# Up-sampling of the small map for the core's own 14 rows, in place of a map of 96 rows

**Profile.** How to read it: one execution, slowest core, us unless ns; L and a number is a source line. 1 busy time by engine, 2 the same in 40 slices (tenths; PEclk the granted TensorE clock), 3 DMA queues, 4 the chain that set the end, 5 groups by cost and what they waited for, 6 DMA issues and landing times.

```text
span 1279.4 us, 36305 instructions; the slowest of 8 cores (1265.3 to 1279.4 us)
## 1 busy us (share of the span) xinstructions
PE 1129.0 (88%) x15964; PEld 975.9 (76%) x15964; DVE 819.9 (64%) x1355; ACT 434.4 (34%) x851; POOL 457.2 (36%) x413
## 2 busy tenths in 40 slices
PE   0886999999979999999999997699678999999997
PEld 0653888888868888888888884355378999999996
DVE  6855899999951111113333338844559999999996
ACT  1444777777652000002000001000045555555542
POOL 1346564111006000001000006835237777777751
PEclk9997999999979999999999997788888999999998
DMA  9489687877541000000000000000000000000000
GB/s 240 97 171 209 125 153 159 152 149 151 122 154 34 2 3 3 3 3 2 3 3 3 3 3 1 1 1 1 0 1 1 1 2 1 7 1 2 7 1 7
DMA packets 60708, 63.27 MB, mean 49 GB/s; under 512 B 15527, under 2 KB 56337, under 8 KB 60039
## 3 DMA queue, kind: packets, MB, share of 16 engines
q1 hardware_dynamic: 53015, 56.57, 21.1%
q10 hardware_dynamic: 7040, 3.02, 1.2%
q0 software_dynamic: 496, 1.35, 0.5%
HBM read 50.24 MB, written 10.69 MB: 48 GB/s over the span
## 4 chain that ended last, share of the span: by engine, by line
PE 73%; DVE 12%; issue 5%; POOL 3%; DMA 3%; DVEq 2%; SPq 1%; ACT 1%; POOLq 0%; ACTq 0%
PE ps L1301 26%; PE ps L1420 14%; PE ps L1337 7%; PE ps L1405 6%; PE ps L1238 4%; DVE pad L1629 4%; PE ps L1225 3%; PE ps L1153 3%; POOL work L707 2%; PE ps L1213 2%; DVE work L1575 2%; PE ps L1370 2%; PE ps L1268 2%; DVE pad L1570 1%; DMA XG<-in_x 1%
## 5 line engine op out<-in xcount | busy, mean ns | idle before, releaser
L1301 PE MATMUL ps<-pad,w1T 128*64 128x96 f32 x6840 | 327.0, 249 | 34.0 <-DVE pad L1629 33.9
L1301 PEld LDWEIGHTS ps<-pad,w1T 128*64 128x64 f32 x6840 | 291.2, 137 | 68.8 <-DVE pad L1629 67.0
L1629 DVE SCALAR_TENSOR_TENSOR pad<-ps,pad 128x96 f32<-128x96 f32 x190 | 48.9, 257 | 285.1 <-PE ps L1301 285.1
L1420 PE MATMUL ps<-Fwin,pad 128*128 128x176 f32 x1296 | 218.9, 315 | 8.2 <-issue 6.5
L1420 PEld LDWEIGHTS ps<-Fwin,pad 128*128 128x128 f32 x1296 | 194.9, 191 | 10.3 <-issue 8.1
L791 POOL TENSOR_TENSOR pad<-pad 128x768 f32<-128x768 f32 x108 | 160.0, 1482 | 86.4 <-PE ps L1405 64.6
L707 POOL TENSOR_TENSOR work<-pad 128x392 f32<-128x392 f32 (+1 forms) x52 | 72.4, 1423 | 195.3 <-DVE pad L1505 195.3
L1058 ACT ACTIVATE pad<-ps 128x384 f32<-128x384 f32 x216 | 94.4, 489 | 87.3 <-PE ps L1405 87.0
L823 ACT ACTIVATE tiny<-tiny 128x1 f32<-128x1 f32 x4 | 0.8, 203 | 331.0 <-DVE tiny L1496 331.0
L1405 PE MATMUL ps<-cst,pad 128*128 128x128 f32 x693 | 98.0, 277 | 6.3 <-DVE pad L1804 4.4
L1570 DVE TENSOR_REDUCE pad<-ps 128x8 f32<-128x968 f32 x72 | 83.6, 1162 | 18.6 <-PE ps L1213 18.6
(11 more groups left out here) (224 smaller groups left out, 1622.1 us busy)
## 6 DMA issues: line engine op xcount, KB each, us to landing
pad<-qparts SPq DMA_DIRECT2D x72, 192.0 KB, 5.2
pad<-values SPq DMA_DIRECT2D x132, 64.3 KB
XG<-in_x SPq DMA_DIRECT2D x4, 1152.0 KB, 13.4
qparts<-work SPq DMA_DIRECT2D x12, 384.0 KB, 6.7
XG<-in_x SPq DMA_DIRECT2D x12, 384.0 KB, 4.2
work<-in_L_conv_feat_s SPq DMA_DIRECT2D x1, 4096.0 KB
work<-kparts SPq DMA_DIRECT2D x36, 96.0 KB, 6.0
qparts<-work SPq DMA_DIRECT2D x12, 192.0 KB, 3.7
```

What stands on the lines that cost most here:

```text
L1301: m = mm(ps[o, bank, 0:W], w1T[:, t, o], rows[:, src, t:t + W], start=False, stop=(t == 8))
L1420: i = mm(ps[:, 3 * (c % 2) + j // 2, 256 * (j % 2):256 * (j % 2) + WINS * CPG], PTS[(2 * c + j // 3) % 4][0:WK, 128 * (j % 3):128 * (j % 3 ...
L1629: V.scalar_tensor_tensor(out=rw, in0=ps[:, bank, 0:W].unsqueeze(1), scalar=0.0, in1=rw, op0=ALU.max, op1=ALU.add).then_inc(S["row_new"], 1)
```

**Old kernel.**

| | us |
|---|---|
| median of 3 runs | 1271.72 |
| lowest and highest run | 1266.65, 1273.37 |
| profiled execution, span of the slowest core (core 1) | 1279.4 |
| spans of the 8 cores in it | 1265.3 to 1279.4 |
| PE busy (TensorE matmul) | 1129.0 (88%) |
| DVE busy (VectorE) | 819.9 (64%) |
| POOL busy (GpSimd) | 457.2 (36%) |
| ACT busy (ScalarE) | 434.4 (34%) |

**Reference program.**

```python
x = x + _L2_conv_ref(_gn(x), w, b)          # layer 2: 3x3 convolution, 128 to 128 channels
# layer 3, with feat_l = _gn(x)
feat_up = jax.image.resize(feat_s, (B, C, 96, 96), method='bilinear')
xg = feat_l * (1.0 + atten)                  # atten: from the mean of each channel over the map
feat_arm = einsum('bchw,oc->bohw', xg, w_fsm)
cat = concatenate([feat_arm, feat_up * 2.0], axis=1)
off_feat = einsum('bchw,oc->bohw', cat, w_off)
om = _conv3x3(off_feat, w_cm, b_cm)          # offsets and mask of the deformable convolution
out = _deform_conv_v2(feat_up, off_y, off_x, mask, w_dcn, b_dcn)
return relu(out) + feat_arm
```

**Patch.**

`upsample_own` copies six rows of the 32x32 product, at a position that is read from a second word of the input `first`, and enlarges these six rows to the core's own 14 rows, straight into `Yo`. The 32x32 product gets a copy of its first row above it and of its last row below it. The map `Y` and its border are gone, and so is the copy from it to `Yo`. Both positions are read from memory before the up-sampling, instead of one after it. The small buffers move to other places in `work`.

```diff
-        first_sb = sb("first_sb", [1, 1], mybir.dt.int32)
+        first_sb = sb("first_sb", [1, 2], mybir.dt.int32)
...
+        ysG = work[:, oY:oY + (FH + 2) * FH]
+        ys = small(FH + 2, FH)
+        yn = small(OWN // 3 + 2, FH)
+        yd = small(OWN // 3 + 1, FH)
+        yr = small(WIN, FH)
+        cd = small(WIN, FH - 1)
...
-            def upsample(src, diff, dst):
-
-                V.tensor_tensor(diff[:, 0:FH - 1], src[:, 1:FH], src[:, 0:FH - 1], ALU.subtract)
-                V.tensor_copy(dst[:, 1:3 * FH:3], src)
-                V.tensor_copy(dst[:, 0:1], src[:, 0:1])
-                V.tensor_copy(dst[:, 3 * FH - 1:3 * FH], src[:, FH - 1:FH])
+            first_own = v.value_load(first_sb[0:1, 0:1], min_val=0, max_val=(CORES - 1) * OWN * W)
+            first_node = v.value_load(first_sb[0:1, 1:2], min_val=0, max_val=(CORES - 1) * OWN // 3 * FH)
+
+
+            def upsample_own():
+
+                n = OWN // 3 + 2
+                v.wait_ge(S["y_ev"], 1)
+                V.tensor_copy(ys[:, 0:1], ys[:, 1:2])
+                V.tensor_copy(ys[:, FH + 1:FH + 2], ys[:, FH:FH + 1])
+                v.drain()
+                V.tensor_copy(yn.rearrange("p a b -> p (a b)"), ysG[:, bass.ds(first_node, n * FH)])
+                v.drain()
+                V.tensor_tensor(yd, yn[:, 1:n], yn[:, 0:n - 1], ALU.subtract)
+                V.tensor_copy(yr[:, 2:WIN:3], yn[:, 1:n - 1])
                 v.drain()
                 for k in (1, 2):
-                    V.scalar_tensor_tensor(out=dst[:, 1 + k:3 * FH - 1:3], in0=diff[:, 0:FH - 1],
-                                           scalar=k * third, in1=src[:, 0:FH - 1], op0=ALU.mult, op1=ALU.add)
-                v.drain()
-            v.wait_ge(S["y_ev"], 1)
-            upsample(ys, yd, yr)
-            upsample(yr.rearrange("p a b -> p b a"), cd.rearrange("p a b -> p b a"),
-                     Y.rearrange("p a b -> p b a"))
+                    V.scalar_tensor_tensor(out=yr[:, k - 1:WIN:3], in0=yd, scalar=k * third, in1=yn[:, 0:n - 1],
+                                           op0=ALU.mult, op1=ALU.add)
+                v.drain()
+                V.tensor_tensor(cd, yr[:, :, 1:FH], yr[:, :, 0:FH - 1], ALU.subtract)
+                V.tensor_copy(Yor[:, :, 1:3 * FH:3], yr)
+                V.tensor_copy(Yor[:, :, 0:1], yr[:, :, 0:1])
+                V.tensor_copy(Yor[:, :, 3 * FH - 1:3 * FH], yr[:, :, FH - 1:FH])
+                v.drain()
+                for k in (1, 2):
+                    V.scalar_tensor_tensor(out=Yor[:, :, 1 + k:3 * FH - 1:3], in0=cd, scalar=k * third,
+                                           in1=yr[:, :, 0:FH - 1], op0=ALU.mult, op1=ALU.add)
+                v.drain()
+            upsample_own()
...
-            V.memset(YG[:, 0:W], 0.0)
-
-            first_own = v.value_load(first_sb[0:1, 0:1], min_val=0, max_val=(CORES - 1) * OWN * W)
...
-                V.memset(YG[:, W + PIX:], 0.0)
...
-            V.tensor_copy(Yo[:], YG[:, bass.ds(first_own, WIN * W)])
```

More of the change, by code:

```diff
@@ L276, in build_program, with small @@
         rows3 = [[m.rearrange("p (a w) -> p a w", w=PW) for m in b] for b in reversed(rows3)]
[L278 to L282, removed]
         Xo = work[:, 0:WIN * W]
         Yo = work[:, WIN * W:2 * WIN * W]
-        Y = YG[:, W:W + PIX].rearrange("p (h w) -> p h w", w=W)
+        Yor = Yo.rearrange("p (h w) -> p h w", w=W)
+        oY = 3 * WIN * W
+        def small(rows_, cols_):
+            v = work[:, ao[1]:ao[1] + rows_ * cols_].rearrange("p (h w) -> p h w", w=cols_)
+            ao[1] += rows_ * cols_
+            return v
+        ao[1] = oY
+        ysG = work[:, oY:oY + (FH + 2) * FH]
[4 more added lines that the diff above has]
+        cd = small(WIN, FH - 1)
         xg = work[:, 2 * WIN * W:3 * WIN * W]
@@ L983, in _ @@
             for hh in range(2):
-                i = nc.scalar.activation(ys[:, 16 * hh:16 * hh + 16, :].rearrange("p a b -> p (a b)"),
+                i = nc.scalar.activation(ys[:, 1 + 16 * hh:1 + 16 * hh + 16, :].rearrange("p a b -> p (a b)"),
                                          ps[:, 5 + hh, :], ACT.Copy, scale=2.0)
@@ L1868 @@
     consts = nc.dram_tensor("in_consts", (C, sum(CWIDTH.values())), F32, kind="ExternalInput").ap()
-    first = nc.dram_tensor("in_first", (1, 1), mybir.dt.int32, kind="ExternalInput").ap()
+    first = nc.dram_tensor("in_first", (1, 2), mybir.dt.int32, kind="ExternalInput").ap()
     out = nc.dram_tensor("out_0_dram", (1, C, OWN, W), F32, kind="ExternalOutput").ap()
@@ L1884 @@
         maps.append({**arrays, "in_consts": np.ascontiguousarray(np.concatenate([made[n] for n in CONSTS], axis=1)),
-                     "in_first": np.array([[core * OWN * W]], np.int32)})
+                     "in_first": np.array([[core * OWN * W, core * (OWN // 3) * FH]], np.int32)})
     r = run_bass_kernel_spmd(nc, maps, core_ids=list(range(CORES)))
```

**After the run.** Run time went down by 1.3%.

| | before | after |
|---|---|---|
| median, us | 1270.65 (4 runs, 1266.65 to 1273.37) | 1253.88 (4 runs, 1248.61 to 1256.55) |
| ratio, with 95% interval | | 0.9874 (0.9844 to 0.9905) |
| profiled execution, slowest core, us | 1279.4 (core 1) | 1254.7 (core 7) |
| spans of the 8 cores in it, us | 1265.3 to 1279.4 | 1245.2 to 1254.7 |
| mean granted TensorE clock of the cores | 0.952 to 0.962 | 0.964 to 0.971 |

The kernel is faster by 1.26%, which is 16.8 us by the medians. The prediction was 1257.5 us with a range of 1251 to 1264.5; the time lies in it. The traced execution of the kernel before is none of its four timed ones: its span of 1279.4 us lies above all of them (1266.65 to 1273.37), while the traced execution after is one of the four (1256.55 us).

The account below looks back on a forecast made before the run. The prediction took layer 2 as bound by TensorE except at its start, where GpSimd's maps held it up. Ending the stage at 889.4 us instead of 904.7 gains 15.3 us, less 1 us; it forecast 1257.5 us, range 1251 to 1264.5.

Parts of the forecast that it names:

- TensorE runs the 288 records without a gap: Layer 2's convolution: all 288 matmul records, 42 of them before the old restart, run unbroken, still starting at 783.7 us.
- long VectorE operations hold GpSimd's maps up: Start of layer 2: three GpSimd row maps took 24.20 us beside VectorE's up-sampling, against 3.66 us for four afterwards.
- is itself off the path: Start of layer 2: VectorE is not on the path, so removing its work frees GpSimd and thereby releases TensorE.
- whether the addition would be late after the change: Layer 2: up-sampling ends near 790 us, before TensorE's first block, so the first addition to x is not late.
- the short up-sampling takes 5 to 7 us: VectorE's whole up-sampling after the change; largest passes have 434 elements in place of 2976, about 0.9 us each.
- the stage ends 15.3 us earlier: Layer 2's convolution on TensorE ends at 889.4 us in place of 904.7.
- less 1 us for slowed maps and a lower clock: Layer 2: 1 us off the gain for maps still slowed a little and a possibly lower clock in an unbroken stretch.
- the pace of before, 0.358 us per record: Layer 2: pace without some eleven low-clock records after the restart, applied to 279 records after the first nine.
- a lower clock in an unbroken stretch is the way to the other side: Layer 2: clock low for four tenths of records, stage ends at 910.3 us, time 1277 us; slower given 0.02.
- the copy to the own rows is worth nothing: VectorE's copy to the own rows ran while it waited for the sigmoid, so removing it gains nothing.
- the deformable part only shifts: The deformable part behind layer 2's convolution only shifts in time.

**Why the prediction was right, and where it was not.**

The main cause: before the change VectorE made the whole 96x96 map ahead of its first addition to x, and this held TensorE up inside the convolution of layer 2. TensorE idled 12.7 us there (3.15 and 9.54 us) and then ran about 11 matmul records at the low level of its clock. After the change it runs all 288 records in one piece of 95.85 us. The changed kernel takes 0.9874 of the time, 16.8 us less by the medians. With a delay of 19.42 us of other VectorE work put back behind the short up-sampling, the median span of the cores was 1264.25 us, against 1264.05 for the kernel before and 1247.35 for the changed one on the same chip. With GpSimd's maps made late in the changed kernel instead, it was 1266.6 us. So each of the two waits, VectorE's addition and GpSimd's maps, makes the gap by itself, and the up-sampling held up both. With all 96 rows kept but made in pieces behind the additions, the gap was gone too and the ratio to the kernel before was 0.9899 (0.9807 to 0.9992). So it was the place of the work that cost the time; doing less of it is one way to clear the place. Whether less work gains anything more is open, since this kernel and the changed one were not run on one chip.

Point by point:

- That TensorE runs the 288 records without a gap: right. The chain has no entry between the first record and the last, and the stage's start did not move (783.43 us against 783.73).
- That long VectorE operations hold GpSimd's maps up: right as far as it goes. Eight maps took 33.57 us before and 10.32 after, and beside one-input statistics four took 3.67 us, their usual time. The Trainium skill, "SBUF — State Buffer", section "Who interferes with whom", says that a VectorE instruction with two inputs in on-chip memory contends with a GpSimd instruction that reads it, and one with a single input outside the two-port modes does not; the traces agree, with 12.42 us for one map beside the last two two-input passes of 2976 elements and 0.92 us for one beside the statistics, which have one input.
- That VectorE "is itself off the path", so that freeing GpSimd releases TensorE: this step failed. VectorE held a wait of its own, for the first addition, that ended at 817.25 us, 3.5 us behind the maps at 813.78. With VectorE late and the maps at their usual pace (3.67 us for four), TensorE idled 15.97 us for the addition and the whole gain was gone. With the maps made first and the full up-sampling behind them, the first eight maps took 9.64 us and TensorE idled 18.81 us for the addition in their place; the ratio was 1.0043 (1.0011 to 1.0074), though the up-sampling also started some 6 us later there. The number still came out, because the change removes both waits: VectorE is free for the addition at 792 us, before TensorE's first block ends at 794. That part of the forecast was sound, since it asked whether the addition would be late after the change; that the reading of before missed the second wait did no harm here by luck, for a change that had freed only GpSimd would have gained little.
- That the short up-sampling takes 5 to 7 us: it took 9.0 us (783.16 to 792.15). Small operations are slowed by GpSimd's maps as well, and most of these ran beside them: the two passes of 434 elements took 1.40 us with GpSimd idle, and 3.02 us beside row maps when these were made late. It ended 2.0 us before the addition could start, so it cost nothing, but the margin is thin.
- That the stage ends 15.3 us earlier, less 1 us for slowed maps and a lower clock: in the two profiled executions it was 25.4 us, of which a part is a difference of clock. The sum took the pace of before, 0.358 us per record, for the stage after; it ran at 95.85 / 288 = 0.333. The difference is the clock: the stage of before ran at 0.77 to 0.94 behind its restart and that of after at 1.00. At 3.87 us per 12 records, the full pace seen after, the stage of before would, by estimate, have ended at 813.8 + 6.7 + 235 x 3.87 / 12 = 896.3 us, 16.7 us after a stage of 95.85 us from the same start (783.7 + 95.85 = 879.6). That agrees with 16.8 us between the medians and with 16.7 us between the cores when both kernels ran on one chip. Two terms were mis-sized, both small. The 1 us had not to be taken off; and at full clock the gap is worth 1.4 us more than at the pace used. This holds if the timed executions of before ran the stage at full clock, which no trace shows.
- That a lower clock in an unbroken stretch is the way to the other side: it did not come about through this change, whose stage ran at 1.00 on all eight cores of two traced executions once its first few us had passed. With the full up-sampling spread behind the additions, on another chip, the unbroken stage ran at 0.80 to 0.97.
- That the copy to the own rows is worth nothing, and the deformable part only shifts: nothing contradicts it; 374.7 us passed behind the stage before and 375.4 after.

What stays open is why the clock in this stage is 1.00 in some runs and 0.77 to 0.97 in others. It did not go with the gap: behind a gap of 16 us TensorE was at 1.00 too, on six of eight cores. The three traces below 1.00 on all cores are of kernels that still make the full map, and the four at 1.00 are of the changed kernel and its two variants with a delay, so that by the traces alone it could be the kernel as well as the chip. The mean clocks on record speak for the chip: the kernel before had a median over its cores of 0.954 on the chip where it took 1281.32 us and of 0.963 on the one where it took 1276.4 us, and on that second chip the changed kernel with VectorE late, whose trace shows 1.00 behind the gap on six cores, had 0.963 as well. The kernel before was not traced there, so this is not shown. The Trainium skill, "TensorE: Matmul & The Clock Gate", Part 1, tells of a peak-current limiter that takes a whole die to 13/16 of the clock once three of its cores run dense matmuls. The traces agree with its level alone: in the execution with VectorE late cores 2 and 3 stood at 0.81 for at least 48 us. They do not agree with its rule, for in the same stretch cores 0 and 1 of the same die were at 1.00, and the changed kernel ran this stage, dense for 95 us, at 1.00 on all eight cores once its first few us had passed.

**What to carry to other kernels.**

Work that an in-order engine does ahead of the first item of a pipeline is on the path even when that engine is idle most of the stage: look at what stands in its program between the last thing it waits for and the first thing others wait for, and either shorten it or spread it into the idle time behind each item. When the profile names one releaser of a gap, look also at which wait the next block has and when that one ended; here a second wait ended only 3.5 us behind the first, and with the second put back alone the whole gain was lost (cores at 1264.25 us against 1247.35). And a difference between two single profiles can hold a difference of clock that is not the change's: here the difference was 24.7 us by the profiles and 16.8 us by the medians.

**What the runs showed of the hardware.**

- A GpSimd operation of 0.92 us beside VectorE passes with two inputs took up to 12.42 us. That one started at 801.36 us, when the first of two passes of about 6 us had begun (800.73), and ended at 813.78, behind the second (812.90), with no other VectorE instruction between the two.
- The slowing goes both ways: a VectorE pass of 434 elements took 0.77 us alone and 1.57 us (3.02 us for two) beside a stream of GpSimd maps.
- After 16 us of idling TensorE ran its first records at the low level (4.18 us for six, against 2.10 before the gap) and was at full clock again about 4 us after the restart. After 9.54 us of idling in the kernel before, it ran eleven or so at the low level (7.14 us for twelve, against 4.03). These 2 to 3 us are part of what each such gap costs.
- An unbroken stretch of the same 288 matmul records took 95 to 96 us in the changed kernel on one chip, with the granted clock at 1.00, and 103 to 109 us in the kernel with the up-sampling spread, on another chip, at 0.80 to 0.97.
- Two cores of a die can stand at a granted clock of 0.81 while the other two of the same die are at 1.00: 94.7 us for 240 records against 79.1 to 79.6 us.
